# A gated attention stage with its score tiles turned: keys on the rows, queries on the columns

## The edit

The score tile is turned: keys stand on its rows and queries on its columns, so that the product with the decay is itself the left operand of the product with the values. The four transposes of a tile and ACT's copy of them go. The exponent is the mask and one product over 96 rows, whose operands (`dd`) DVE fills once a chunk, and it is double-buffered in the two halves of `psT`. The keys are laid into slots by ACT (`ml_keys`) in place of eight DMAs a chunk. ACT copies each tile's context and row sums to SBUF (`ml_out`), and DVE divides by the normaliser once a chunk (`ml_norm`), after tile 1 of the next chunk and ahead of `ml_heads`. The copies that spread the values go from DVE to ACT, behind `ml_out`, as the exponentials of the gates are too. Loop helpers that only unroll the chunks are replaced by plain loops.

```diff
...
-                    mm = pe.transpose(psX[0:32, 0:P], agate, ident)
+                    pe.transpose(psX[0:32, 0:P], agate, ident)
+                    mm = pe.matmul(psX[0:96, P:P + SEQ], afold, cst[:, C_FOLD:C_FOLD + SEQ], start=True, stop=True)
...
+            def ml_logits(c, u, t):
+
+                n = c * TPC + t
+                need(pe, M["decay"], n - 1)
+                if n == 0:
+                    pe.wait_ge(A["prob"], N_MID)
+                    pe.wait_ge(w_in, N_W)
+                if t == 0:
+                    pe.wait_ge(M["mix_free"], c * NP_ + MP.index("a") + 1)
+                dec = psT[:, (n % 2) * CW:(n % 2 + 1) * CW]
+                m = cmask[:, P + 2 * SEQ:P + 3 * SEQ]
+                pe.matmul(dec.rearrange("p (a k) -> p a k", a=8), cmask[:, 0:P], spread(m.unsqueeze(1), [P, 8, SEQ]),
+                          start=True, stop=False, skip_group_check=True)
+                pe.matmul(dec, dd[:, u, 0, t * P:(t + 1) * P], dd[:, u, 1, :], start=False, stop=True,
+                          skip_group_check=True).then_inc(M["logit"], 1)
+
             def ml_score(c, u, t):
+
                 n = c * TPC + t
                 need(pe, M["prod"], n)
...
                 for b in range(2):
                     o = t * P + b * SEQ
                     for i in range(ROWS):
                         rows = slice(32 * i, 32 * i + 32)
-                        pe.matmul(psS[b * SEQ:(b + 1) * SEQ, i * CW:i * CW + P].rearrange("p (a k) -> p a k", a=2),
-                                  xT[rows, u, o:o + SEQ], mkbd[rows, u, :, o:o + SEQ], start=True, stop=True,
-                                  skip_group_check=True, tile_position=(32 * i, SEQ * b))
-                pe.matmul(dec, cmask[:, 0:P], spread(m.unsqueeze(1), [P, 8, SEQ]), start=True, stop=False, skip_group_check=True)
-                for b in range(2):
-                    pe.matmul(psT[b * SEQ:(b + 1) * SEQ, CW:2 * CW].rearrange("p (a k) -> p a k", a=8),
-                              cst[0:32, C_SEL + t * SEQ:C_SEL + (t + 1) * SEQ], abd[0:32, u, b, :, :], start=False, stop=False,
-                              skip_group_check=True)
+                        mm = pe.matmul(psS[:, i * CW + b * SEQ:i * CW + (b + 1) * SEQ], mkbd[rows, u, 2 * t + b, :],
+                                       xT[rows, u, o:o + SEQ], start=True, stop=True,
+                                       skip_group_check=True, tile_position=(32 * i, 0))
+                mm.then_inc(M["score"], 1)
+
+            def ml_mix(n):
+                c, t = divmod(n, TPC)
+                pe.wait_ge(M["prod"], n + 1)
+                need(pe, M["ctx_done"], n)
+                if n == 0:
+                    pe.wait_ge(A["ctx_done"], N_MID)
                 if t == 0:
-                    pe.wait_ge(M["mix_free"], (c + 1) * NP_)
-                mm = pe.matmul(dec, ident, spread(negM[u][:, t, :].unsqueeze(2), [P, 8, SEQ]), start=False, stop=True,
-                          skip_group_check=True)
-                mm.then_inc(M["score"], 1)
-
-            def ml_turn(n, t):
-                pe.wait_ge(M["prod"], n + 1)
-                need(pe, M["turned_out"], n)
+                    pe.wait_ge(M["mix_free"], c * NP_ + MP.index("v") + 1)
                 for j in range(4):
-                    mm = pe.transpose(psT[:, j * P:(j + 1) * P], prob[t % 2][:, j * P:(j + 1) * P], ident)
-                mm.then_inc(M["turned"], 1)
-
-            def ml_mix(n, u, t):
-                pe.wait_ge(M["turned_out"], n + 1)
-                need(pe, M["ctx_done"], n)
-                for j in range(4):
-                    mm = pe.matmul(psV[:, j * 66:(j + 1) * 66], probT[t % 2][:, j * P:(j + 1) * P], vm[:, u, t, j, :],
+                    mm = pe.matmul(psV[:, j * 66:(j + 1) * 66], prob[n % 2][:, j * P:(j + 1) * P], vm[:, c % 2, t, j, :],
                                    start=True, stop=True)
                 mm.then_inc(M["ctx_full"], 1)
 
...
+            for n in range(NT):
+                c, i = divmod(n, TPC)
+                ml_logits(c, c % 2, i)
+                ml_score(c, c % 2, i)
+                if c + 1 < NCH and (i, 0) in MSLOT:
+                    ml_prepare(c + 1, 1 - c % 2, MSLOT[i, 0])
+                if n:
+                    ml_mix(n - 1)
+                if c + 1 < NCH and (i, 1) in MSLOT:
+                    ml_prepare(c + 1, 1 - c % 2, MSLOT[i, 1])
+            ml_mix(NT - 1)
+            pe.wait_ge(M["ctx_done"], NT)
...
+                elif ph == "v":
+                    act.wait_ge(M["mix_full"], n + 1)
+                    if c < 2:
+                        act.wait_ge(M["ones"], 3)
+                    src = psX[:, :].rearrange("p (t b j d) -> p t b j d", t=TPC, b=2, j=4)
+                    for h2 in range(2):
+                        rows = slice(h2 * SEQ, (h2 + 1) * SEQ)
+                        for b in range(2):
+                            o = h2 * 32 + b * 16
+                            ins = act.copy(vm[rows, u, :, :, o:o + 16], src[rows, :, b, :, :])
+                    ins.then_inc(M["mix_free"], 1)
                 elif ph == "m":
                     act.wait_ge(M["nm"], c + 1)
-                    act.activation(enm[u], enm[u], ACT.Exp).then_inc(M["enm"], TPC)
+                    act.activation(enm[u], enm[u], ACT.Exp).then_inc(M["enm"], 1)
...
+            def ml_keys(c, u):
+
+                need(act, M["score"], (c - 1) * TPC)
+                for a in range(2):
+                    ins = act.activation(mkbd[:, u, :, a * SEQ:(a + 1) * SEQ], ctx_of(c).rearrange("p (o k) -> p o k", o=2 * TPC), ACT.Copy,
+                                         scale=cst[:, C_PAIR + a:C_PAIR + a + 1])
+                ins.then_inc(M["k_up"], 1)
 
             attention(0)
-
-            def ml_turned(n, t, early):
-                act.wait_ge(M["turned"], n + 1)
-                if not early:
-                    act.wait_ge(M["ctx_full"], n - 1)
-                act.copy(probT[t % 2], psT[:, 0:CW]).then_inc(M["turned_out"], 1)
-
-            def ml_decay(c, t):
-                n = c * TPC + t
-                act.wait_ge(M["score"], n + 1)
-                if not (is_first(c) and t < 2):
-                    act.wait_ge(M["turned"], n - 1)
-                act.activation(prob[t % 2], psT[:, CW:2 * CW], ACT.Exp).then_inc(M["decay"], 1)
+            ml_keys(0, 0)
+
+            def ml_decay(n):
+
+                act.wait_ge(M["logit"], n + 1)
+                need(act, M["ctx_full"], n - 1)
+                act.activation(prob[n % 2], psT[:, (n % 2) * CW:(n % 2 + 1) * CW], ACT.Exp).then_inc(M["decay"], 1)
+
+            def ml_out(n):
+                c, t = divmod(n, TPC)
+                act.wait_ge(M["ctx_full"], n + 1)
+                need(act, M["var"], c - 1)
+                act.copy(sums[:, c % 2, t, :], psV[:, 0:264]).then_inc(M["ctx_done"], 1)
 
...
+            for n in range(NT):
+                c, i = divmod(n, TPC)
+                for k in range(n * N_FILL // NT, (n + 1) * N_FILL // NT):
+                    fill(k)
+                ml_decay(n)
+                if n:
+                    ml_out(n - 1)
+                if c + 1 < NCH:
+                    for ph in (("x",), ("pre",), (), ("v", "m"))[i]:
+                        ml_prepare(c + 1, 1 - c % 2, ph)
+                    if i == 2:
+                        ml_keys(c + 1, 1 - c % 2)
+            ml_out(NT - 1)
+            act.wait_ge(M["var"], NCH)
+            act.wait_ge(M["summed"], NCH)
...
-                    a4 = aT.rearrange("p (b k) -> p b k", b=2).unsqueeze(2)
-                    d4 = cst[0:32, C_DEL:C_DEL + 8].unsqueeze(1).unsqueeze(3)
-                    dve.tensor_tensor(abd[0:32, u, :, :, :], spread(a4, [32, 2, 8, SEQ]), spread(d4, [32, 2, 8, SEQ]),
-                                      ALU.mult).then_inc(M["mix_free"], 1)
+                    own = spread(cst[0:32, C_DEL:C_DEL + 4].unsqueeze(2), [32, 4, P])
+                    chain.link(dve.tensor_tensor(dd[0:32, u, 1, :].rearrange("p (j k) -> p j k", j=4),
+                                                 spread(MT.unsqueeze(1), [32, 4, P]), own, ALU.mult))
+                    for b in range(2):
+                        rows = slice(32 * (b + 1), 32 * (b + 2))
+                        own = spread(cst[rows, C_DEL:C_DEL + 8].unsqueeze(2), [32, 8, SEQ])
+                        ins = dve.tensor_tensor(dd[rows, u, 0, :].rearrange("p (j k) -> p j k", j=8),
+                                                spread(psX[rows, P:P + SEQ].unsqueeze(1), [32, 8, SEQ]), own, ALU.mult)
+                    ins.then_inc(M["mix_free"], 1)
...
-            def ml_ctx(n, u, t):
-                hb = tmp[:, u, :].rearrange("p (t h d) -> p t h d", t=TPC, h=8)
-                dve.wait_ge(M["ctx_full"], n + 1)
-                pv = psV[:, 0:264].rearrange("p (j k) -> p j k", j=4)
-                nr = nrm.rearrange("p (j k) -> p j k", j=4)
-
-                if t == 0:
-                    dve.wait_ge(M["enm"], n + 4)
```

(150 more changed lines are left out.)

2 lines of the change are left out of this document (1 added, 1 removed).

## The program it belongs to

```python
log_fg = log_sigmoid(fgate);  cs = cumsum(log_fg)
log_D = where(tril, cs[s] - cs[t] + igate[t], -inf)
max_log_D = max(log_D, over t)
D = exp(log_D - max_log_D)
C = (q @ k.T / sqrt(16)) * D
normalizer = maximum(abs(sum(C, over t)), exp(-max_log_D))
h = (C / (normalizer + 1e-6)) @ v
out = multihead_layernorm(h) * weight          # over the 16 features of each head
x = layernorm(x + out)
```

## Where the time went without the edit

| | |
|---|---|
| time, median of 3 runs | 1267.77 us (1267.41 to 1276.27) |
| the profiled execution | 1273.04 us, span 1270.7 us |
| busy over the span | PE 82%, PE weight loads 56%, DVE 65%, ACT 46%, POOL 51% |
| granted TensorE clock over the span | 0.89 of full speed |
| chain that ended last, over the span | PE 53%, DVE 23%, ACT 8%, issue 7%, POOL 7%, DMA 2% |
| the gated stage | its first exponent begins at 203 us, its last head norm ends at 421 us |
| from 280 to 320 us, inside the stage | of 40.00 us PE is busy 36.52, DVE 26.23, POOL 12.35, ACT 11.31 |

### One profiled run, no edit

One profiled execution on the slowest core, in us unless ns is written; L12 is line 12 of the kernel. 1 busy time (PEld: TensorE's weight loads), 2 busy tenths in 40 slices (PEclk: granted clock), 3 DMA queues, 4 the chain that ended last, 5 costly groups with the idle time before them and its releaser, 6 DMA issues.

```text
span 1270.7 us, 40017 instructions
## 1 busy us (share of the span) xinstructions
PE 1042.6 (82%) x16567; PEld 715.1 (56%) x16567; DVE 821.5 (65%) x2157; ACT 584.0 (46%) x840; POOL 643.4 (51%) x595
## 2 busy tenths in 40 slices
PE   5889888989997347999989998899988733999980
PEld 2556564555554333666666666666665632888870
DVE  2656564566666784877788787887777732555545
ACT  3666642332331005666756565666656300444434
POOL 5555440333335534666657576667767434444443
PEclk9999977788879567999999899999999855999995
DMA  6010001222222000000000000000002001222217
GB/s 190 20 36 19 12 10 68 81 98 101 92 79 93 0 1 1 4 3 3 3 3 18 5 13 9 13 9 10 13 11 76 31 21 49 58 58 58 59 32 198
DMA packets 49240, 52.64 MB, mean 41 GB/s; under 512 B 6564, under 2 KB 36773, under 8 KB 48822
## 3 DMA queue, kind: packets, MB, share of 16 engines
q1 hardware_dynamic: 35240, 24.05, 6.9%
q10 hardware_dynamic: 9504, 17.58, 3.6%
q0 software_dynamic: 4320, 8.47, 2.0%
HBM read 19.85 MB, written 28.58 MB: 38 GB/s over the span
## 4 chain that ended last, share of the span: by engine, by line
PE 53%; DVE 23%; ACT 8%; issue 7%; POOL 7%; DMA 2%; SPq 0%; ACTq 0%; POOLq 0%; DVEq 0%
PE psS L959 7%; PE psT L785 6%; PE psS L775 4%; DVE small L1286 4%; PE psV L800 4%; PE psV L973 4%; POOL sS L586 3%; PE psX L739 3%; ACT sS L1046 3%; PE psV L806 3%; DVE rec L1292 3%; PE psT L885 2%; PE psT L880 2%; PE psS L762 2%; ACT kv L1037 2%
## 5 line engine op out<-in xcount | busy, mean ns | idle before, releaser
L586 POOL TENSOR_TENSOR sS<-sS,small 128x512 f32<-128x512 f32 x320 | 327.1, 1044 | 264.1 <-DVE small L1286 263.3
L1286 DVE TENSOR_REDUCE small<-sS 128x16 f32<-128x1024 f32 x160 | 194.8, 1217 | 144.4 <-ACT sS L1046 142.9
L1046 ACT COPY sS<-psS 128x1024 f32<-128x1024 f32 x160 | 162.3, 1014 | 151.4 <-PE psS L775 151.1
L785 PE MATMUL psT<-cst,sS 128*128 128x128 f32 x1280 | 180.0, 285 | 0.7 <-ACT PT L1051 0.7
L785 PEld LDWEIGHTS psT<-cst,sS 128*128 128x128 f32 x1280 | 141.7, 144 | 62.5 <-issue 54.6
L1051 ACT ACTIVATE PT<-psT 128x1024 f32<-128x1024 f32 x160 | 164.9, 1031 | 9.4 <-PE psT L785 9.3
L1292 DVE RECIPROCAL rec<-psV 128x128 f32<-128x128 f32 x160 | 152.0, 950 | 8.6 <-PE psV L806 8.0
L800 PE MATMUL psV<-PT,kv 128*32 128x64 f32 x5120 | 106.5, 225 | 19.8 <-DVE q L1293 15.3
L665 POOL DMA_INDIRECT yg<-kv x71 | 68.9, 970 | 105.9 <-DVE kv L1525 104.0
L775 PE MATMUL psS<-kv,q 32*64 32x256 f32 x2560 | 113.3, 411 | 2.9 <-ACT q L1040 1.9
L800 PEld LDWEIGHTS psV<-PT,kv 128*32 128x32 f32 x5120 | 81.3, 111 | 48.4 <-issue 36.1
(11 more groups left out here) (199 smaller groups left out, 1736.3 us busy)
## 6 DMA issues: line engine op xcount, KB each, us to landing
xg<-filler ACTq DMA_DIRECT2D x66, 260.0 KB, 2.4
kv<-xg SPq DMA_DIRECT2D x71, 65.0 KB
kv<-in_w_e SPq DMA_DIRECT2D x1, 2736.0 KB, 10.2
xs<-in_x SPq DMA_DIRECT2D x8, 256.0 KB, 3.0
vm<-in_ctx SPq DMA_DIRECT2D x8, 256.0 KB, 3.4
early<-ctxT SPq DMA_DIRECT2D x64, 32.0 KB, 2.0
ctxT<-yg SPq DMA_DIRECT2D x8, 256.0 KB, 4.3
sS<-yg SPq DMA_DIRECT2D x8, 256.0 KB, 5.0
```

Of the source, the lines that this page charges most:

```text
L586: g.tensor_tensor(p, p, spread(rmax[n % 3][:, 8 * h:8 * h + 8].unsqueeze(2), [P, 8, SEQ]), ALU.subtract).then_inc(A["shifted"], 1)
L785: mm = pe.transpose(psT[:, j * P:(j + 1) * P], sS[:, n % 4, j * P:(j + 1) * P], ident)
L1046: act.copy(sS[:, n % 4, :].rearrange("p (i k) -> p i k", i=ROWS), sS_bank[:, :, 0:256]).then_inc(A["copied"], 1)
L1286: dve.tensor_reduce(rmax[n % 3], sS[:, n % 4, :].rearrange("p (h k) -> p h k", h=16), AX.X, ALU.max).then_inc(A["peak"], 1)
```

## Expected

The prediction took VectorE's order as the limit: 25.9 us a chunk, a gain of 1 us times 7 chunks and about 8 us in the first and last, gives 1253 us; with 14 to 28 us for the clock, it predicted 1267 us, range 1243 to 1290.

## On the chip

The kernel now needs 2.6% more time.

The kernel became slower: 1300.05 us (median of 4 runs, 1298.37 to 1310.95) against 1272.02 us before (4 runs). The ratio is 1.026, 95% interval 1.0187 to 1.0332. All ratios here leave out runs in a state in which the same kernel is slower throughout (one of these four before, 1297.14 us), so they are not the quotients of the medians. The change was forecast at 1267 us, in a range that ended at 1290.

What follows compares the result with a forecast made beforehand.

Steps and rivals of the forecast that it cites:

- the sum: Gated stage, one chunk: first to second, second to third and third to next first product, together 25.9 us.
- The removed TensorE work (67.1 us): Gated stage: selecting products and transposes, 42.8 + 24.3 us, go; some 60 us saved only if TensorE alone set the pace.
- At full clock a chunk takes 25.9 us: Gated stage: gain of 1 us times 7 chunks, about 8 us in the first and last chunks, giving 1253 us.
- From the second product to the third: Within a chunk: later gate exponentials add 0.8 us, the normaliser 2.3 us; 7.32 becomes about 10.5 us.
- From first to second: Within a chunk: only the exponent product is left ahead; about 4 us becomes about 3.3 us, saving 1 us.
- From the third product to the next chunk's first: Between chunks: GpSimd's chain, then moments and normed input, about 2.8 us; 15.57 becomes at least 12.1 us.
- The clock costs an estimated 2 to 4 us a chunk: Gated stage: TensorE idles several us a chunk; at half clock, gate, value and exponent products cost 14 to 28 us.
- the strongest way to a slower time: Gated stage: the clock stays at half throughout and the kernel takes about 1290 us; slower by over 1% had chance 0.30.
- A range up to 1290 us: Whole kernel: range 1243 to 1290 us around 1267 us.

## Review

### Why the prediction was wrong

The main cause of the slower time is TensorE's clock. With the selecting products and transposes taken out, the engine ran at half clock (0.54 of full from 230 to 385 us, against 0.83 before) through the whole gated stage, and everything that was left on it took longer. Adding 60 us of products that nobody reads, nine a chunk, brought the clock to 0.94 and the kernel from 1300.05 to 1267.42 us: 33 us of gain from added work, and by the ratios to the kernel before (1.026 and 0.9937) 3.2%. The runs show that such products bring the clock back; that their lack, and no other part of the change, let it fall is the likeliest reading, not tested apart.

A second cause, of like size, is the new order of work on ScalarE and VectorE: three moves in it (the gates' exponentials and the copies of the values ahead of ScalarE's copy of the context, and the normaliser one tile earlier on VectorE), with nothing added and the clock still at 0.52, gave 1271.46 us. The larger part of this cost, the longer stretch from a chunk's second product to its third, had been forecast in the sum (10.5 us, 10.89 measured). The three moves and four idle products a chunk together gave 1240.33 us, 60 us below the change and 2.1% below the kernel before (interval 1.0 to 3.2%).

- *The removed TensorE work (67.1 us) would bring little by itself, because VectorE's order becomes the limit.* Right, as far as the runs can show it. At a clock of 0.94, with the nine idle products in it, the new kernel takes 26.1 us a chunk against 26.9 before; with the three moves and four idle products, at 0.90, 22.4 us.
- *At full clock a chunk takes 25.9 us.* Nearly right: 26.1 us was measured with nine idle products a chunk in it, at a clock of 0.94.
- *From the second product to the third about 10.5 us, since the gates' exponentials and the normaliser now come ahead.* Right: 10.89 us in the change, at half clock, and 10.58 to 10.65 in most chunks with nine idle products.
- *From first to second about 3.3 us, since only the exponent product is ahead.* That was for full clock: 3.0 us in most chunks with nine idle products. In the change, at a clock of 0.54, it was 5.18 us.
- *From the third product to the next chunk's first at least 12.1 us, set by GpSimd.* Nearly right at a lifted clock: 11.94 to 12.29 us in most chunks with nine idle products, where the moments start 0.04 to 0.40 us after GpSimd ends. At half clock it was 14.64 us, and GpSimd had been done for 2.29 us when the moments began. What the sum left out is the copies of the values: moved to ScalarE, they stand behind the copy of the context, which waits for the value product (1.98 us at half clock), and VectorE waits for what comes after. With these copies and the gates' exponentials put ahead, and the clock still at 0.53, the stretch fell to 12.73 us.
- *The clock costs an estimated 2 to 4 us a chunk, 14 to 28 us in all.* This is the step that failed. The mechanism was named, and half clock through the whole stage was told as the strongest way to a slower time, with 1290 us. But the term was too small, and the forecast took its lower end (1253 + 14 = 1267 us). The lifted clock was worth 5.1 us a chunk (31.2 to 26.1 us) and 33 us in all, though the idle products themselves take time, and in the better order 4.6 us a chunk (27.0 to 22.4) and 31 us in all (1271.46 to 1240.33). Nor are waits needed for half clock, as its reason had it: with the three moves TensorE was busy 153.62 of 155 us, at a clock of 0.52.
- *A range up to 1290 us.* It ended at the time named for half clock throughout, 10 us below the measured one, and no sum led to it: the prediction's own terms give 1253 + 28 = 1281 us. Half clock entered the forecast at the lower end of its stated price, and the wait for the values' copies that comes with it not at all.

What stays open is which property of the work the clock follows. The runs show that it does not follow the busy time of the profile alone; they do not say what sets it. How the time gained by the three moves divides between ScalarE's two (1286.23 us alone, a ratio of 1.0107) and the normaliser's (1295.35 us alone, 1.0152) is not settled either, though the chunk shrank more with ScalarE's (2.7 us against 1.0).

### What to carry to other kernels

Work taken from TensorE is worth its time only at the clock that the rest of the work then gets: before counting on it, look in the profile at the clock of stretches of the same kernel whose work on TensorE is like what will be left, and if it is low there, price the rest at 1.2 GHz as the main case, not as the tail. If the clock falls, a few products that nobody reads, placed where the engine would wait, tell in one run whether it was the clock. And when a copy moves to an engine that runs in order, ask what the instruction ahead of it waits for: here the copies of the values, behind one that waited for the value product, held up VectorE by 2.29 us in a chunk although GpSimd, the expected limit, was done. These late copies cost next to nothing where the clock was high, so a wait found at half clock can go with the clock alone.

### What the runs showed of the hardware that was not expected

- TensorE can stay at half clock with hardly a wait: with the three moves of ScalarE's and VectorE's work and nothing added it was busy 40.00 of 40 us at a granted clock of 0.54 in one window and 0.50 in another, by the profile's modelled busy time. The Trainium skill, "TensorE: Matmul & The Clock Gate", Part 1, says that the throttled clock is the default and activity releases it. Adding nine idle products a chunk agrees (0.54 to 0.94). The page's table "Why this matters for your kernels" advises against idle gaps between bursts of products; with the three moves alone the profile shows next to none to avoid, and the clock stayed at half, so here the measurement decides: avoiding gaps was not enough.
- Added work can pay: nine products of 128 x 512 float32 a chunk, 60.2 us busy in all, made the kernel 33 us faster; four, on an engine already busy throughout, 31 us faster.
- The turned score products took longer at a higher clock: with 128 columns of weights and 64 moving, 22.7 us at a clock near full (with nine idle products, 196 to 400 us) and 18.2 us of loads; unturned, with 64 and 128, 16.5 us and 7.9 us of loads in the kernel before, at a clock of 0.83 from 230 to 385 us. That the loads are the reason was not tested.
